# Layer 1 begins sequence by sequence, its second group's rows are gathered plainly, and the experts' first row loads go out ahead of layer 1's weights

### What is the reference?

```
x = x + tanh(g) * L0_xattn(layernorm(x), ctx, ctx)
x = x + tanh(g) * L0_ffn(layernorm(x))        # 6 experts per token
x = x + tanh(g) * L1_xattn(layernorm(x), ctx, ctx)
x = x + tanh(g) * L1_ffn(layernorm(x))
```

### Which lines change?

Layer 1's front for group 0 is done by sequence (`FRONT0`, `turn_first`, `project_first` and their like): its first sequence needs only the first 12 gathers. The second group's 24 gathers become plain ones into six more idle buffers (`y_next`), added by DVE (`add_next`). The plain gathers carry a small POOL copy (`rest`) behind each but the first four. On POOL the order becomes: 17 gathers of group 0, the power of sequence 0, 7 gathers, 4 of group 1, the power of sequence 1, 20 of group 1. The accumulating gathers of groups 2 and 3 move to slots 12 and 9, so that four of them stand ahead of the power of groups 1 and 2. By slots, 17 then stand between `power_x` of group 2 and `power_f` of sequence 0. Groups 4 to 7 keep slot 13. SP stacks group 0's k and q by sequence, and loads x of groups 4 and 5 only once group 1 is normalised, since two of the new buffers are theirs. The biased, rounding and low-part steps on ACT and DVE have versions by sequence of the same shape of work, halved and doubled in number.

In the experts' stage the two weight pieces that were ahead of the first row loads are issued behind the row loads of steps 2 and 4, and the later pieces, their rounding and their remainders come four steps later. The diff is cut to its core:

```
+        rested = sb("rested", [P, 2 * TT * TOP_K])
...
-                for i in range(2):
-                    sp.dma_start(stage1[i % 2][:, :], weights1[:, i * n1:(i + 1) * n1]).then_inc(loaded1[i % 2], 16)
...
-                    if n % 8 == 0 and 2 <= n // 8 + 1 < PIECES1:
+                    if n in (2, 4):
+                        i = n // 2 - 1
+                        sp.dma_start(stage1[i][:, :], weights1[:, i * n1:(i + 1) * n1]).then_inc(loaded1[i], 16)
+                    if n % 8 == 4 and 2 <= n // 8 + 1 < PIECES1:
...
-                    if n % 8 == 1 and n // 8 < PIECES1:
+                    if n % 8 == 5 and n // 8 < PIECES1:
...
-                    if n % 8 == 2 and n // 8 < PIECES1:
+                    if n % 8 == 6 and n // 8 < PIECES1:
...
-            GATHER_AT = NORM_X + 2
             FRONT = {"k0": 4, "k1": 7, "x0": 19, "x1": 21, "q0": 23, "q1": 25, "v0": 27, "v1": 29}
+
+
+            FRONT0 = {"k0": 1, "k1": 3, "xs0": 12, "qs0": 14, "v0": 16, "v1": 18, "xs1": 30, "qs1": 33}
+            norm_at = lambda g: NORM_X + 3 if g == 1 else NORM_X
...
+            y_next = [x_tok[r][:, :, :].rearrange("p t d -> p (t d)") for r in (4, 5)] \
+                + [r[:, :, :].rearrange("p n q -> p (n q)") for r in (hid, inverse)] \
+                + [att[:, :, :, :].rearrange("p n k q -> p (n k q)").bitcast(F32),
+                   hid_half[:, :, :, :].rearrange("p n k q -> p (n k q)").bitcast(F32)]
...
+                    if g in (4, 5):
+                        sp.wait_ge(normed.sem, normed.at(norms(1)))
...
+                    k_at, q_at = (FRONT["q1"] - 2 + late, FRONT["q1"] + 1 + late) if g else (8.5 + .5 * n, FRONT0[f"qs{n}"] + 2)
+                    steps += [(k_at, stack, n, k_stack, 0, (qk_hi, qk_hi, qk_lo)),
+                              (q_at, stack, n, q_stack, 2, (qk_hi, qk_lo, qk_hi)),
...
+                def turn_first(b):
+                    pe.wait_ge(normed.sem, normed.at(norms(0, b)))
+                    front.wait_free(pe, (0, f"xs{b}"))
+                    for dt in range(DT):
+                        for qt in range(2):
+                            at = dt * SEQ + qt * P
+                            mm = pe.transpose(front.bank((0, f"xs{b}"))[:, at:at + P], xn[:, 2 * b + qt, dt * P:(dt + 1) * P], ident)
+                    mm.then_inc(front.full, 1)
...
+                def project_first(b):
+                    front.wait_free(pe, (0, f"qs{b}"))
+                    front.wait_read(pe, (0, f"xs{b}"))
...
+                def add_first(b, k):
+
+                    if (b, k) == (0, 0):
+                        dve.wait_ge(x_in[0], 16)
+                    if k % 4 == 0:
+                        dve.wait_ge(y_got[b][k // 4], 2 * min(4, TOP_K - k) * 16)
+                    dve.drain()
+                    rows = x_of(b).rearrange("p t d -> p (t d)")
+                    V.tensor_tensor(rows, rows, y_first[k][:, b * 2 * D:(b + 1) * 2 * D], ALU.add)
+
+                def add_next(k):
+
+                    if k == 0:
+                        dve.wait_ge(x_in[1], 16)
+                    if k % 4 == 0:
+                        dve.wait_ge(y_next_got[k // 4], TT * min(4, TOP_K - k) * 16)
+                    dve.drain()
+                    rows = x_tok[1][:, :, :].rearrange("p t d -> p (t d)")
+                    V.tensor_tensor(rows, rows, y_next[k], ALU.add)
...
+                    xs0, qs0, xs1, qs1 = (FRONT0[s] for s in ("xs0", "qs0", "xs1", "qs1"))
+                    steps += [(xs0 - 3 + .1 * k, add_first, 0, k) for k in range(TOP_K)]
+                    steps += [(xs0 - 2, moments_first, 0), (xs0 - 1, normalise_first, 0), (xs0 + 1, low_first, 0)]
+                    steps += [(xs0 + 1.2 + .1 * k, add_first, 1, k) for k in range(4)]
+                    steps += [(qs0 + 1, low_q_first, 0)]
+                    steps += [(xs1 - 4 + .1 * k, add_first, 1, k) for k in range(4, TOP_K)]
+                    steps += [(xs1 - 3, moments_first, 1), (xs1 - 1, normalise_first, 1), (xs1 + 1, low_first, 1),
+                              (qs1 + 1.5, low_q_first, 1)]
+                else:
+                    if g == 1:
+                        steps += [((9, 9.5, 11, 11.5, 13, 13.2)[k], add_next, k) for k in range(TOP_K)]
+                    steps += ([(norm_at(g), moments_x), (norm_at(g) + 1.5, more_moments_x), (norm_at(g) + 2.2, last_moments_x),
+                               (norm_at(g) + 4.2, normalise, 0), (norm_at(g) + 4.8, normalise, 1)]
...
+            def rest(n):
+
+                nc.gpsimd.tensor_copy(rested[:, n:n + 1], minus_half[:, 0:1])
 
             def steps_pool(pool, g):
 
+                def gather_first(k, tt):
+
+                    nc.gpsimd.indirect_dma_start(y_first[k][:, tt * D:(tt + 1) * D], None, ys[:, :],
+                                                 bass.IndirectOffsetOnAxis(y_row[:, tt, k:k + 1], axis=0)) \
+                      .then_inc(y_got[tt // 2][k // 4], 16)
+                    if (tt // 2, k) > (0, 1):
+                        rest(TT * k + tt)
+
+                def gather_next(k, tt):
+
+                    nc.gpsimd.indirect_dma_start(y_next[k][:, tt * D:(tt + 1) * D], None, ys[:, :],
+                                                 bass.IndirectOffsetOnAxis(y_row[:, TT + tt, k:k + 1], axis=0)) \
+                      .then_inc(y_next_got[k // 4], 16)
+                    rest(TT * (TOP_K + k) + tt)
+
+                def power_first(b):
+                    tts = slice(2 * b, 2 * b + 2)
+                    pool.wait_ge(var_done.sem, var_done.at(norms(0, b)))
...
-                steps = [(NORM_X + 1, power_x)]
-                if g + 1 < GROUPS:
-                    steps += [(GATHER_AT + 3 * k + .75 * tt, add_routed, pool, g + 1, k, tt)
+                if g == 0:
+
+                    first = [(gather_first, k, 2 * b + tt) for b in range(PAIR) for k in range(TOP_K) for tt in range(2)]
+                    then = [(gather_next, k, tt) for k in range(TOP_K) for tt in range(TT)]
+                    order = first[:17] + [(power_first, 0)] + first[17:] + then[:4] + [(power_first, 1)] + then[4:]
+                    steps = [(.25 * i, *step) for i, step in enumerate(order)]
+                else:
+                    steps = [(norm_at(g) + 1, power_x)]
+                if 0 < g < GROUPS - 1:
+                    steps += [(norm_at(g) + (-2 if g < 3 else 2) + 3 * k + .75 * tt, add_routed, pool, g + 1, k, tt)
                               for k in range(TOP_K) for tt in range(TT)]
                 for n, late in sequences(g):
                     steps += [(WO_AT + 2 + late, power_f, n)]
...
-                for k in range(TOP_K):
-                    for tt in range(TT):
-                        nc.gpsimd.indirect_dma_start(y_first[k][:, tt * D:(tt + 1) * D], None, ys[:, :],
-                                                     bass.IndirectOffsetOnAxis(y_row[:, tt, k:k + 1], axis=0)) \
-                          .then_inc(y_got[k // 2], 16)
...
```

More of the change, by code:

```diff
@@ L1345, in build @@
             front = Ring(psum[6:7], sem("c_front_full"), [sem("c_front_read")],
-                         by_slot([(TURN * g + at, (g, s)) for g in range(GROUPS) for s, at in FRONT.items()]
+                         by_slot([(TURN * g + at, (g, s)) for g in range(GROUPS) for s, at in (FRONT if g else FRONT0).items()]
                                  + [(ROW * n + TURN_AT, (n, "turn")) for n in range(NQ)]))
@@ L1478, in project @@
                               a_hi[:, dt, :], a_lo[:, dt, :]) for dt in range(DT)]).then_inc(front.full, 1)
+                def turn_first(b):
[9 more added lines that the diff above has]
+                    front.wait_read(pe, (0, f"xs{b}"))
+                    for m in range(2):
+                        mm = product(pe, front.bank((0, f"qs{b}"))[:, m * SEQ:(m + 1) * SEQ],
+                                     [(weight(w_hi, "wq1", dt * D + m * P, P), weight(w_lo, "wq1", dt * D + m * P, P),
+                                       xt_hi[:, dt, columns(b)], xt_lo[:, dt, columns(b)]) for dt in range(DT)])
+                    mm.then_inc(front.full, 1)
                 def turn_x(dt):
-                    pe.wait_ge(normed.sem, normed.at(g))
+                    pe.wait_ge(normed.sem, normed.at(norms(g)))
                     front.wait_free(pe, (g, f"x{dt}"))
@@ L1592, in down @@
                     mm.then_inc(down_done.sem, 1)
[L1594 to L1597, removed]
+                places = FRONT if g else FRONT0
+                steps = ([(places[f"k{m}"], project, "k", m, ct_hi, ct_lo) for m in range(2)]
+                         + [(places[f"v{n}"], values_of, n) for n in range(2)])
+                if g == 0:
+                    steps += [(FRONT0[f"xs{b}"], turn_first, b) for b in range(PAIR)]
+                    steps += [(FRONT0[f"qs{b}"], project_first, b) for b in range(PAIR)]
+                else:
+                    steps += [(FRONT[f"x{dt}"], turn_x, dt) for dt in range(DT)]
```

(15 more changed lines are left out.)

93 lines of the change are left out of this document (59 added, 34 removed).

### Where does the old version spend its time?

One profiled execution on the slowest core, in us unless ns is written; L12 is line 12 of the kernel. 1 busy time (PEld: TensorE's weight loads), 2 busy tenths in 40 slices (PEclk: granted clock), 3 DMA queues, 4 the chain that ended last, 5 costly groups with the idle time before them and its releaser, 6 DMA issues.

```text
span 1344.9 us, 26475 instructions
## 1 busy us (share of the span) xinstructions
PE 1022.2 (76%) x8597; PEld 703.1 (52%) x8597; DVE 855.5 (64%) x1982; ACT 641.0 (48%) x1128; POOL 621.5 (46%) x844
## 2 busy tenths in 40 slices
PE   4997889887508898888322656888888888899886
PEld 2665656555308888888210223555555554565564
DVE  3775666756625666866532654767677677787654
ACT  2443234334406676676210343666655556665662
POOL 0157788778861212111467768382746556000000
PEclk9999999998758999999656667998898989899997
DMA  8343464323338888887637565454545545111110
GB/s 302 131 169 143 179 218 151 115 111 113 120 127 245 278 280 271 270 276 229 224 67 128 82 123 92 108 89 101 106 104 112 97 100 97 50 52 48 42 34 16
DMA packets 127731, 188.25 MB, mean 140 GB/s; under 512 B 21872, under 2 KB 101360, under 8 KB 127088
## 3 DMA queue, kind: packets, MB, share of 16 engines
q1 hardware_dynamic: 93040, 133.06, 30.6%
q0 software_dynamic: 34560, 53.50, 18.0%
HBM read 98.15 MB, written 75.24 MB: 129 GB/s over the span
## 4 chain that ended last, share of the span: by engine, by line
POOL 16%; PE 16%; DVE 8%; issue 7%; DMA 2%; ACT 2%; DVEq 1%; POOLq 0%; ACTq 0%
POOL x_tok L1888 14%; PE bank L347 8%; PE bank L1590 3%; DVE row_max L1778 3%; PE bank L1546 2%; DMA x_tok<-ys,y_row 2%; POOL prob L1918 1%; DVEq L1843 1%; PE bank L1527 1%; DVE spikes L1844 1%; PE bank L1504 1%; ACT hid L1668 1%; DVE v_one L1764 1%; POOL rstd L1896 1%; POOL mixed L1918 1%
## 5 line engine op out<-in xcount | busy, mean ns | idle before, releaser
L1888 POOL DMA_INDIRECT x_tok<-ys,y_row x168 | 274.5, 1634 | 53.5 <-issue 48.6
L1778 DVE TENSOR_REDUCE row_max<-bank 128x2 f32<-128x512 f32 x256 | 164.1, 683 | 68.6 <-PE bank L1504 65.6
L1644 ACT ACTIVATE prob<-bank 128x512 f32<-128x512 f32 x256 | 137.5, 589 | 87.1 <-PE bank L1527 83.4
L1006 POOL DMA_INDIRECT xs<-w_hi,slot_row x144 | 146.5, 1017 | 56.4 <-DVE slot_row L893 33.9
L1274 POOL COPY row_share<-row_tile 128x1 f32 x224 | 45.2, 248 | 193.9 <-DMA row_tile<-xs 182.7
L1900 POOL TENSOR_TENSOR rstd_f<-var_eps_f,minus_half 128x2 f32<-128x2 f32 x16 | 14.3, 894 | 218.4 <-DVE var_eps_f L1707 218.4
L1504 PE MATMUL bank<-k_stack,q_stack 48*128 48x256 f16 x512 | 54.8, 294 | 72.3 <-DVE row_max L1778 66.4
L347 PE MATMUL bank<-xf_hi,w_hi 128*128 128x256 f16 x256 | 76.4, 298 | 35.9 <-DVE xf_lo L1827 28.4
L1113 PE MATMUL bank<-ident,row_tile 128*128 128x128 f16 x896 | 62.1, 225 | 44.8 <-issue 24.1
L347 PE MATMUL bank<-xt_tile,w_routed 128*128 128x128 f16 x1344 | 91.5, 228 | 0.0
L1160 ACT ACTIVATE xt_tile<-bank 128x1024 f16<-128x1024 f16 x56 | 57.4, 1025 | 61.5 <-PE bank L1113 60.6
(11 more groups left out here) (218 smaller groups left out, 2655.5 us busy)
## 6 DMA issues: line engine op xcount, KB each, us to landing
row_tile<-xs SPq DMA_DIRECT2D x224, 144.0 KB, 3.0
ys<-y_tile SPq DMA_DIRECT2D x56, 512.0 KB, 3.9
w_routed<-in_weights_r SPq DMA_DIRECT2D x4, 2048.0 KB, 10.4
inverse<-den_mid SPq DMA_DIRECT2D x64, 128.0 KB
xs<-zeros SPq DMA_DIRECT2D x32, 144.0 KB, 3.1
ctx_t<-in_ctx SPq DMA_DIRECT2D x8, 512.0 KB, 3.7
ct_mid<-ct SPq DMA_DIRECT2D x8, 512.0 KB, 2.6
ct<-ct_mid SPq DMA_DIRECT2D x8, 512.0 KB, 4.5
```

What stands on the lines that cost most here:

```text
L1006: nc.gpsimd.indirect_dma_start(xs[:, :], bass.IndirectOffsetOnAxis(slot_row[p][:, tt, k:k + 1], axis=0), x_whole[g % 3][:, tt, :], None) \
L1644: nc.scalar.activation(prob[:, h % NPR, :, :], seconds.bank((n, h))[:, :], ACT.Exp, scale=float(HD) ** -0.5).then_inc(seconds.reader((n, h ...
L1778: V.tensor_reduce(row_max[n % PAIR][:, :, m, j], firsts.bank((n, 2 * j + m))[:, :].rearrange("p (q k) -> p q k", q=2), AX_X, ALU.max).then ...
L1888: nc.gpsimd.indirect_dma_start(x_tok[g % NXT][:, tt, :], None, ys[:, :], bass.IndirectOffsetOnAxis(y_row[:, g * TT + tt, k:k + 1], axis=0) ...
```

### How fast was the old version?

| what | value |
|---|---|
| median of 3 runs | 1348.85 us (1346.96 to 1358.17) |
| the profiled execution's own time | 1347.56 us |
| its span in the profile | 1344.9 us |
| mean granted TensorE clock | 0.88 of full speed |
| busy share PE, DVE, ACT, POOL | 76%, 64%, 48%, 46% |

### Faster or slower?

Faster: a run takes 1.4% less time than it did.

The changed kernel ran in **1326.42 us** (median of 5 runs, 1326.0 to 1336.0), the kernel before in 1349.91 us beside it: a ratio of 0.986, 95% interval 0.983 to 0.989, that is 18.9 us less (14.7 to 23.1). The ratio is not the quotient of the two medians, which are 23.5 us apart. The forecast was 1332 us, 15.8 us less, which lies in that interval; the measured time lies in the forecast's range, 1322 to 1344 us.

The account below looks back on a forecast made before the run. POOL was taken to bound layer 1's start, up to the first `power_f`; 15.0 us less there and 0.8 us at the experts' first rows made 15.8 us off the profiled 1347.56 us: 1332 us, range 1322 to 1344 us.

Parts of the forecast that it names:

- What bounds layer 1's start: Layer 1, first gather to first `power_f`: POOL sets the time, 176.0 us before; its shift reaches the end unreduced.
- The ledger: POOL, first gather to `power_f`: gathers, powers and waits sum to 161.0 us against 176.0, 15.0 us less.
- Rival 1: Layer 1's start: DVE's adds shut POOL out, all 15.1 us of them lost to POOL; 1347 us, chance 0.12.
- The walk through the powers: POOL's waits ahead of each power in layer 1's start, followed one by one: 2.6 us in all.
- rival 2: Layer 1's start: DVE and PE aren't ready, `power_f` comes at about 821 us; 1340 us, chance 0.12.
- rival 3: Layer 1's start: plain gathers beside DVE cost 2.19 us each all through, 33.4 us more; 1365 us, chance 0.06.
- What I cost at nothing: Layer 1's start: group 1's six adds (7.6 us of DVE) and the split front lie beside POOL's gathers, costing nothing.
- The experts' term: Experts' first rows: without two weight issues ahead on SP, rows go out 0.8 us earlier; bounds nothing and 2 us.
- Layer 1's term: Layer 1, first gather to first `power_f`: POOL's reordered work takes 15.0 us less.

Follow-up runs that it names:

- moved rows alone: The kernel before with only the experts' first two weight pieces moved behind the first row loads and the later pieces four steps later: 1349.34 us, ratio 0.994.
- memset kernel: The changed kernel with each small POOL copy behind a plain gather replaced by a memset that reads nothing: 1337.88 us, ratio 0.991.
- the eight kernels with the whole move: Kernels with the change's experts' part complete: first two weight pieces behind the first row loads, later four pieces four steps later; row load to first gather 244.6 to 250.4 us.
- layer 1 alone: The changed kernel with the experts' weight pieces back ahead of the first row loads: 1337.41 us, ratio 0.983.

### Why was the prediction right?

**What bounds layer 1's start: right.** The time to `power_f` was POOL's. Over the twelve kernels, whose `power_f` came between 146.9 and 176.0 us after the first gather, the next power of a group followed it by 40.8 to 42.7 us, so its shift is carried on. That it reached the end unreduced, to 0.3 us, is partly luck: the stretch behind varies by 9.5 us between kernels with the same code there.

**The ledger: right in sum, with errors that cancelled.** Four plain gathers 5.1 us (5.2 predicted). 44 with a copy, from 662.89 to 730.63 less the two powers among them: 65.9 us, 1.50 each (62.9 at 1.43). 28 accumulating 51.4 (52.6). 17 more 31.0 (33.5). Powers 4.8 (4.2). Waits 1.56 (2.6). Sum 159.7 (161.0). The plain gathers with copies were under-priced by 3.0 us, the accumulating ones over-priced by 3.7. The 15.0 us stand against 16.3 in this pair of profiles; against the 172.3 us of the moved rows alone they would stand against 12.5. POOL and DVE side by side show why:

```profile
720.60 1.11 POOL L2010 COPY rested<-minus_half 128x1 f32<-128x1 f32 x1
721.87 1.95 POOL L2024 DMA_INDIRECT att<-ys,y_row  x1 [0.16 <-issue]
```

```profile
720.44 2.52 DVE L1795 TENSOR_TENSOR x_tok<-x_tok 128x1024 f32<-128x1024 f32 x2 [1.30 <-issue]
...
725.55 1.23 DVE L1795 TENSOR_TENSOR x_tok<-x_tok,inverse 128x1024 f32<-128x1024 f32 x1
```

Beside 2.52 us of adds the copy took 1.11 us and the gather 1.95; by themselves they take 0.19 and 0.98:

```profile
705.99 0.98 POOL L2024 DMA_INDIRECT hid<-ys,y_row  x1 [0.15 <-issue]
707.32 0.98 POOL L2024 DMA_INDIRECT hid<-ys,y_row  x1 [0.15 <-issue]
```

**Rival 1 (adds shut POOL out): about half true, and paid for.** The undisturbed pitch is 1.33 us, so 44 gathers lost 65.9 - 58.5 = 7.4 us, an estimate, to the 14.0 us of DVE's adds that ran beside them and what else ran. All adds took 16.4 us and not the predicted 15.1: a half add takes 0.76 us, not half of 1.26. The rule of the Trainium skill that was cited with this rival (SBUF — State Buffer, "Who interferes with whom"), an exclusive lock that blocks the later of the two, comes near in this collision, 1.89 of 2.52 us, and not in the sum. Nor is it the copies alone that lose: in the memset kernel, whose copies' places read nothing and took 0.12 us each, five gathers beside 7.4 us of adds took 1.15 to 1.44 us instead of 0.95, 1.7 us lost.

**The walk through the powers: right to a few us.** At 24.4, 41.7, 82.2, 127.0 and 159.7 us after the first gather, where 24, 41, 79, 125 and 161 stood. No power waits more than 1.56 us for DVE, so rival 2 did not come; nor rival 3, which needed 1.79 us for a plain gather. But two of the powers were close: sequence 1's variance ended at 699.46 us and group 2's at 784.78, and POOL began these powers at 699.55 and 784.86. There DVE was as late as POOL, so cheaper gathers alone would have gained little at those powers.

**What I cost at nothing** held with the copies: group 1's adds and the split front lay beside POOL's gathers. Without the copies that cover fell, by a stop on DVE or ACT, and the second power was late with POOL behind it, as the text said of that case; the cause I hadn't.

**The experts' term: its start right, its size open.** SP's rows went out 0.84 us earlier, 0.8 predicted. In all, from layer 0's last rest to the first gather, the change's trace is 3.3 us shorter, beyond the bound of 2; over the eight kernels with the whole move it takes 250.7 to 256.5 us, against 259.4 and 259.5 in the two without any of it. The moved rows alone gave a ratio of 0.994 (0.990 to 0.998), 3 to 13 us, above that bound too; but the change and layer 1 alone can't be told apart (0.986 and 0.983). If the term is more than 0.8 us, what is more arises within the stage; why, is open. Layer 1's term, 16.3 us against 15.0, can't explain a gain above 16 us; this one could.

### What carries over to other kernels?

On an engine that works through a list in order, add up the work that stands ahead of each small operation that others wait for. The change shortened that work by 16 us; moving the small operation ahead of some of it gave 28 to 35 us more, and its sign was in the profile of before: 11.75 us of DVE idle for a power of 1.31 us. Before reading a few us from one profile, see how far a stretch with the same code spreads from kernel to kernel. A copy that does nothing between DMA issues may still pay: time it both ways.

### What was not expected of the hardware?

With plain gathers issued one behind the other at about 1.26 us (copies left out or replaced by memsets of 0.12 us), an engine stood about 6 us with its operands ready, beginning 29 to 34 us after the first of them, in three profiles of three: DVE 5.83 and 6.51 us, and ACT 6.1 of its 9.68 us (PE's product was there at 687.8). With copies, 0.27 us on average and a pitch of 1.50 us in the change, none stood there, in seven of seven; nor before the change, where only 24 such gathers follow each other.

Copies don't keep off all such waits. Three kernels with copies have one of 2.8 to 2.9 us on DVE, 59 to 61 us after the first gather. In eight profiles of twelve ACT stands 7.6 to 11.8 us in layer 0, such as 11.58 us ahead of 324.87 us in the profile after, while POOL scatters rows with a copy behind each; whether all was ready there I have not followed.

What the engine waited for no view names. The Trainium skill (Runtime: NRT & Kernel Launch, "Instruction fetch mechanics") says that each engine fetches its instructions through a DMA queue of its own, mostly hidden. A fetch held up behind POOL's transfers would look like this, but no run here shows that it is one. In the ten kernels with the new order the profile has one instruction packet of 16 KB on queue q8, 28 to 30 us after the first gather and 1.0 to 1.5 us long, with the stop and without it; inside the two stops of DVE it has none.
